# Attention contexts with tokens in partitions and denominators as a 33rd value column, in a kernel of gated cross-attention and a mixture of experts, with a new loop order

## The edit

The mix now takes 128x128 blocks of the fp32 probabilities as stationary operand and the values of one head, widened by a column of ones (33 columns), as moving operand: 12 matmuls for a group of heads in place of 16. The result has tokens in partitions, and the 33rd column of each of 8 pieces is the denominator. VectorE takes the reciprocal of 128x8, multiplies with it broadcast along 32 columns, and TensorE turns the result back (two fp32 128x128 transposes, `context_turn`) into the same bank of PSUM, from which ScalarE and VectorE make high and low part. The values' tile grows by the columns of ones, which GpSimd sets once.

The low part of the third weight chunk of each sequence goes from GpSimd to VectorE (`weight_low`), and ScalarE no longer writes a scaled copy of that chunk. The order of calls is new on all engines: k is projected and stacked before q; the turns and logits of b-2 come later in the step; the second layernorm's `norm` of b-2 is at the middle of step b where that of b-1 was at its end; `v_mul(b+1)` comes before the second transposed scores and `o_mul(b-1)` last. ScalarE's order (not shown) follows that of the others: `split_chunk(b - 1, 2)` near the start of the step, `qk_high` of k before that of q, `v_out(b + 1)` within step b, and `x2_high` and `x2_turn_out` of b-2. Behind the loop, both remaining output projections are placed ahead of the first expert block's products; before they were behind the first product and within the third block. The late routing begins one block earlier (`LATE_TOP, LATE_TABLE` from 6, 13 to 5, 12).

```diff
@@ -39,6 +39,8 @@
 HG = H // 4
 EPS = 1e-5
 WS = 16.0
+VW = HD + 1
+VPAD = 2 * TT * H
 MASKED = -1.0e30
 NEVER = -3.0e38
 
...
@@ -127,7 +129,7 @@
         y_raw = [carve(region_a, KT * T) for _ in range(2)]
         q_stack.append(stacked())
         k_stack.append(stacked())
-        v_sb = [carve(region_a, TT * D).rearrange("p (t d) -> p t d", t=TT) for _ in range(2)]
+        v_sb = [carve(region_a, TT * H * VW).rearrange("p (t h w) -> p t h w", t=TT, h=H) for _ in range(2)]
         probs = [carve(region_a, 3 * 4 * P).rearrange("p (s h t) -> p s h t", s=3, h=4) for _ in range(HG)]
 
         region_q = sb("region_q", [P, 3 * KT * T], F32)
...
@@ -278,6 +279,14 @@
             if g == 1 and isinstance(b, int) and b >= B - 2:
                 return pb if final(b) else pa
             return uden_bank
+
+        def token_rows_of(b, g):
+
+            return uden(b, g)[:, 0:TT * 4 * VW].rearrange("p (c w) -> p c w", w=VW)
+
+        def turned_context(b, g):
+
+            return uden(b, g)[:, 0:T]
 
         def attn_out(b):
 
...
@@ -369,30 +381,32 @@
                 if has(b):
                     shift(b, 0, q)
                 if has(b - 2):
-                    row_store(b - 2)
-                if has(b - 1) and has(b):
-                    sp.wait_ge(wlo_done, b * WC)
-                    load_chunk(b * WC + 2, 2)
+                    results(b - 2)
                 if has(b + 2):
                     sp.wait_ge(yT_done, b + 1)
                     sp.dma_start(y_raw[q], y[bass.ds(b + 2, 1)].rearrange("a p n -> (a p) n"),
                                  ).then_inc(y_in[q], 16)
-                if has(b):
-                    shift(b, 1, q)
-                if final(b):
-                    return
                 if has(b + 1):
+                    sp.wait_ge(wlo_p, b * 2 + 1)
+                    load_chunk(b * WC + 3, 0)
                     if begun(b * HG):
                         sp.wait_ge(t_mm, b * HG)
                     sp.sem_inc(stood_alone, 1)
-                    stack(0, q_stack[1 - q], b + 1, 1 - q)
-                    stack(1, k_stack[1 - q], b + 1, 1 - q)
-                    sp.wait_ge(wlo_done, b * WC + 1)
-                    load_chunk(b * WC + 3, 0)
-                    sp.wait_ge(wlo_done, b * WC + 2)
+                    stack(1, HI, (0, 1), b + 1, 1 - q)
+                if has(b):
+                    shift(b, 1, q)
+                if has(b + 1):
+                    stack(1, LO, (2,), b + 1, 1 - q)
+                    stack(0, HI, (0, 2), b + 1, 1 - q)
+                    stack(0, LO, (1,), b + 1, 1 - q)
+                if has(b - 1):
+                    sp.wait_ge(wlo_v, b)
+                    load_chunk(b * WC + 2, 2)
+                if has(b - 2):
+                    row_store(b - 2)
+                if has(b + 1):
+                    sp.wait_ge(wlo_p, b * 2 + 2)
                     load_chunk(b * WC + 4, 1)
-                if has(b - 1):
-                    results(b - 1)
 
             steps(sp, step)
 
@@ -445,7 +459,7 @@
             def split_chunk(b, buf):
                 act.wait_ge(w_in[buf], (b + 1) * 16)
                 raw = region_w[:, buf * WE:(buf + 1) * WE]
-                if final(b) and buf > 0:
+                if buf == 2 or (final(b) and buf == 1):
                     act.activation(w_hl[HI][:, bass.ds((b * WC + buf) * WE, WE)], raw, ACT.Copy,
                                    scale=WS).then_inc(whi_done, 1)
                     return
...
@@ -490,10 +505,10 @@
                                scale=float(HD) ** -0.5 / (WS * WS)).then_inc(exp_done, 1)
 
             def ctx_high(b, g):
-                act.wait_ge(umul_done, b * HG + g + 1)
+                act.wait_ge(ct_mm, b * HG + g + 1)
                 if begun(b):
                     act.wait_ge(o_mm, b)
-                act.activation(ctx_hl[HI][:, g, :], ctx32[g][:, :], ACT.Identity,
+                act.activation(ctx_hl[HI][:, g, :], turned_context(b, g), ACT.Identity,
                                bias=bc[:, 2, g:g + 1]).then_inc(ctxhi_done, 1)
 
             def x2_high(b):
...
@@ -682,21 +708,21 @@
             def step(b, q, r):
                 if has(b + 1):
                     y_low(b + 1, 1 - q)
+                if has(b - 2):
+                    rstd(b - 2, var2, ve2, rs2, rstd2)
+                if final(b):
+                    x2_low(b - 2)
                 if has(b):
                     w_low(b, 0)
+                if has(b - 2) and not final(b):
+                    x2_low(b - 2)
                 if has(b) and not final(b):
                     w_low(b, 1)
+                if has(b):
                     add_bo(b)
                 if has(b + 2):
                     rstd(b + 2, var1, ve1, rs1, rstd1)
-                if has(b - 1) and not final(b):
-                    rstd(b - 1, var2, ve2, rs2, rstd2)
-                if has(b + 2):
                     x_low(b + 2)
-                if has(b - 1) and not final(b):
-                    x2_low(b - 1)
-                if has(b) and not final(b):
-                    w_low(b, 2)
 
             steps(pool, step)
 
...
@@ -853,19 +878,24 @@
                 elif g == 1 and isinstance(b, int) and b == B - 2:
                     pe.wait_ge(v_done, B)
                 elif final(b):
-                    pe.wait_ge(umul_done, (B - 2) * HG + 1)
+                    pe.wait_ge(ctx_done, (B - 2) * HG + 1)
                 elif begun(b * HG + g):
-                    pe.wait_ge(umul_done, b * HG + g)
-                for tk, w, col in ((0, T, 0), (1, P, P)):
-                    for part in range(2):
-                        for h in range(4):
-                            left = onesf[:, :] if part else v_sb[q][:, tk, (4 * g + h) * HD:(4 * g + h + 1) * HD]
-                            p = probs[g][:, 0:2, h, :] if tk == 0 else probs[g][:, 2:3, h, :]
-                            o = uden(b, g)[32 * h:32 * h + 32, part * T + col:part * T + col + w]
-                            mm = pe.matmul(o.rearrange("p (s t) -> p s t", t=P), left, p,
-                                           start=(tk == 0 and part == 0), stop=True,
-                                           skip_group_check=True)
+                    pe.wait_ge(ctx_done, b * HG + g)
+                rows_out = token_rows_of(b, g)
+                for tq in range(TT):
+                    for h in range(4):
+                        for tk in range(tq + 1):
+                            mm = pe.matmul(rows_out[:, tq * 4 + h, :], probs[g][:, tq + tk, h, :],
+                                           v_sb[q][:, tk, 4 * g + h, :], start=(tq == 0 and h == 0),
+                                           stop=True, skip_group_check=True)
                 mm.then_inc(pv_mm, 1)
+
+            def context_turn(b, g):
+                pe.wait_ge(umul_done, b * HG + g + 1)
+                for t in range(TT):
+                    mm = pe.transpose(turned_context(b, g)[:, t * P:(t + 1) * P], ctx32[g][:, t * P:(t + 1) * P],
+                                      cst[:, C_ID:C_ID + P])
+                mm.then_inc(ct_mm, 1)
 
             def o_mul(b):
                 pe.wait_ge(ctx_done, (b + 1) * HG)
...
@@ -938,38 +968,43 @@
                     mix(b - 1, 0, 1 - q)
                 if has(b + 1):
                     x_turn(b + 1)
+                if final(b):
+                    r_turn(b - 2)
                 if has(b):
                     shift_turn(b, 0)
                     pe.wait_ge(max_done, b * HG + 1)
                     scores(b, 1, q)
-                if has(b - 2) and has(b):
+                if has(b + 1):
+                    k_mul(b + 1)
+                if has(b - 1):
+                    context_turn(b - 1, 0)
+                if has(b + 1):
+                    q_mul(b + 1)
+                if final(b):
+                    r_mul(b - 2)
+                if has(b):
+                    shift_turn(b, 1)
+                    pe.wait_ge(max_done, b * HG + 2)
+                    pe.wait_ge(shift_in[0], (b + 1) * 16)
+                    scores_t(b, 0, q)
+                if has(b - 2) and not final(b):
                     r_turn(b - 2)
                 if has(b - 1):
                     mix(b - 1, 1, 1 - q)
-                if has(b - 2) and not has(b):
-                    r_turn(b - 2)
                 if has(b + 1):
-                    q_mul(b + 1)
-                if has(b - 2) and not final(b - 1):
+                    v_mul(b + 1)
+                if has(b - 1) and not final(b):
+                    context_turn(b - 1, 1)
+                if has(b - 2) and not final(b):
                     r_mul(b - 2)
-                if has(b):
-                    shift_turn(b, 1)
-                if has(b + 1):
-                    k_mul(b + 1)
-                if has(b):
-                    pe.wait_ge(max_done, b * HG + 2)
-                    pe.wait_ge(shift_in[0], (b + 1) * 16)
-                    scores_t(b, 0, q)
```

(179 more changed lines are left out.)

54 lines of the change are left out of this document (27 added, 27 removed).

## What the kernel has to compute

```python
# B=8 sequences of T=256 tokens, D=256, H=8 heads of HD=32; E=8 experts, F=512, K=2
x = x + tanh(g_xattn[0]) * xattn(layernorm(x), ctx_1024, Wq, bq, Wk, bk, Wv, bv, Wo, bo)
x = x + tanh(g_ffn[0]) * moe(layernorm(x), Wg, W1, b1, W2, b2, W3, b3)

def xattn(x, y, ...):
    q, k, v = heads(x @ Wq.T + bq), heads(y @ Wk.T + bk), heads(y @ Wv.T + bv)
    logits = einsum('bhqd,bhkd->bhqk', q, k) / sqrt(HD) + causal
    attn = softmax(logits)
    ctx = einsum('bhqk,bhkd->bhqd', attn, v)        # the part that is computed in another way
    return merge_heads(ctx) @ Wo.T + bo

def moe(x, ...):                                    # 4096 (token, expert) pairs
    topv, topi = top_k(x @ Wg.T, 2)
    h = silu(x @ W1[e].T + b1[e]) * (x @ W2[e].T + b2[e])
    return sum over the two experts of softmax(topv) * (h @ W3[e].T + b3[e])
```

## Baseline

| | |
|---|---|
| time, median of 3 runs | 390.96 us (389.72 to 391.44) |
| profiled execution, its own time | 387.13 us |
| its span | 385.2 us |
| TensorE matmuls busy | 308.5 us (80%) |
| VectorE busy | 276.0 us (72%) |
| ScalarE busy | 204.0 us (53%) |
| GpSimd busy | 206.1 us (53%) |

### Profiler output for the unedited kernel

One profiled execution on the slowest core, in us unless ns is written; L12 is line 12 of the kernel. 1 busy time (PEld: TensorE's weight loads), 2 busy tenths in 40 slices (PEclk: granted clock), 3 DMA queues, 4 the chain that ended last, 5 costly groups with the idle time before them and its releaser, 6 DMA issues. The chain is left out here.

```text
span 385.2 us, 8837 instructions
## 1 busy us (share of the span) xinstructions
PE 308.5 (80%) x2870; PEld 216.9 (56%) x2892; DVE 276.0 (72%) x605; ACT 204.0 (53%) x334; POOL 206.1 (53%) x162
## 2 busy tenths in 40 slices
PE   0667779797887887616999999999999999999710
PEld 0445557575665675403566666666666666666510
DVE  3645789787989887896976989966666666666610
ACT  3346779777977878403355655444444444444310
POOL 6125749575957676105355556545555565555331
PEclk9958999989999999875999999999999999999985
DMA  7965555837474667872134324324433223233210
GB/s 254 271 188 106 187 158 174 218 113 219 140 189 151 188 151 222 282 272 56 57 84 83 58 37 63 59 43 59 61 63 58 48 44 57 47 55 48 30 14 0
DMA packets 29253, 44.35 MB, mean 115 GB/s; under 512 B 6592, under 2 KB 23104, under 8 KB 28832
## 3 DMA queue, kind: packets, MB, share of 16 engines
q1 hardware_dynamic: 21728, 34.38, 30.0%
q0 software_dynamic: 7488, 9.48, 15.3%
HBM read 29.06 MB, written 9.37 MB: 100 GB/s over the span
## 5 line engine op out<-in xcount | busy, mean ns | idle before, releaser
L781 PE MATMUL ps<-ffn_w_hi,xn 128*128 x312 | 100.3, 383 | 0.3 <-ACT xn L590 0.3
L736 POOL DMA_INDIRECT out<-y_out,scatter_rows x24 | 38.3, 1597 | 40.6 <-issue 19.8
L781 PE MATMUL ps<-ffn_w_lo,xn 128*128 x156 | 59.8, 384 | 0.0
L726 POOL DMA_INDIRECT region_x<-token_rows,gather_rows x39 | 40.3, 1034 | 35.1 <-DMA token_rows<-region_q 13.7
L781 PE MATMUL ps<-ffn_w_hi,region_w 128*128 x312 | 57.5, 273 | 2.0 <-DVE region_w L1536 1.5
L655 POOL TENSOR_TENSOR ffn_w_lo<-region_w,ffn_w_hi 128x1024 f32 (+1 forms) x22 | 47.3, 2156 | 10.1 <-ACT region_w L453 10.0
L1523 DVE SCALAR_TENSOR_TENSOR region_w<-ps,region_a 128x512 f32<-128x512 f32 x78 | 50.2, 686 | 0.3 <-issue 0.3
L781 PEld LDWEIGHTS ps<-ffn_w_hi,xn 128*128 128x128 f16 x312 | 30.9, 99 | 33.9 <-issue 2.2
L584 ACT ACTIVATE region_w<-ps 128x512 f16<-128x512 f32 x39 | 23.3, 596 | 48.1 <-PE ps L1024 48.1
L781 PE MATMUL ps<-ffn_w_lo,region_w 128*128 x156 | 42.5, 273 | 0.0
L1519 DVE COPY slot_gate<-region_x 128x1 f32 x39 | 6.0, 153 | 48.7 <-PE ps L781 48.3
(11 more groups left out here) (171 smaller groups left out, 705.9 us busy)
## 6 DMA issues: line engine op xcount, KB each, us to landing
region_w<-in_wffn SPq DMA_DIRECT2D x24, 512.0 KB, 4.3
region_a<-region_q SPq DMA_DIRECT2D x48, 128.0 KB, 3.4
region_a<-in_bffn SPq DMA_DIRECT2D x2, 1920.0 KB, 7.4
region_a<-in_y SPq DMA_DIRECT2D x8, 256.0 KB, 3.7
out<-region_x SPq DMA_DIRECT2D x8, 256.0 KB, 4.9
token_rows<-x2h SPq DMA_DIRECT2D x8, 256.0 KB
region_x<-in_x SPq DMA_DIRECT2D x1, 1792.0 KB, 10.3
region_a<-in_bffn SPq DMA_DIRECT2D x1, 1280.0 KB, 6.3
```

The lines of the kernel that those rows point to most:

```text
L726: pool.indirect_dma_start(xg[q], None, table, bass.IndirectOffsetOnAxis(ap=idx_g[:, i:i + 1], axis=0),).then_inc(xg_in[q], 16)
L736: pool.indirect_dma_start(out_flat[0:known, :], bass.IndirectOffsetOnAxis(ap=idx_s[:, i:i + 1], axis=0), yo[place(i)], None, bounds_check= ...
L781: mm = pe.matmul(dst, left(a, k), right(c, k), start=(n == 0), stop=(n == 3 * kts - 1))
```

## Forecast, written ahead of the run

No engine was taken as full; a step waits for a ring of VectorE's late q and k low parts and their stacking DMAs. Loop -6 us and passage behind it -2.5 sum to -8.5: 382.5 us, range 373 to 391.

## Timing with the edit

The kernel now needs 5.2% more time.

The changed kernel takes 409.67 us (median of four runs, 408.93 to 413.20) against 391.04 us (389.72 to 391.44) for the kernel before: ratio 1.0515, 95% interval 1.0473 to 1.0557, so about 5% slower. Where the executions of one kernel fall into a faster group and a slower one at a lower granted clock, the faster ones are compared. The profiled execution took 408.99 us with a span of 407.2 us, against 385.2 us before.

The account below looks back on a forecast made before the run.

Parts of the forecast that it names:

- The price of the mix: TensorE in the attention loop: twelve matmuls with fp32 stationaries, each perhaps two passes, take 1.3 to 2.6 us; two turns add 0.3.
- The passage to the experts: Behind the loop: two output projections move into TensorE's 7.3 us wait for the first gather, four reciprocals go; -2.5 us.
- The length of a step: Attention loop: two steps take 30 us, so a step is 15 us, with TensorE busy 12.0 of it.
- -0.8 us a step: Attention loop: a step comes to about 14.2 us, -0.8 in each of eight, -6 in all.
- The reciprocal: VectorE in the loop: 1.75 us, twice a step; eight columns should cost about a tenth, so VectorE gives up 3.2 us.
- VectorE's busy time: Attention loop: reciprocals give up 3.2 us, one weight low part adds 1.2 to perhaps 2; net about -1.5 us a step.
- the 9.2 us of waiting for the stacked operands: First scores in the loop wait 9.2 us for late stacking DMAs of q and k low parts; most should go.
- the new order: Attention loop: k before q starts the stacking earlier, so most of the 9.2 us wait of the first scores should go.
- The strongest way to the slow side: TensorE: fp32 weight loads don't overlap, passes over 0.11 us, step about 15.6 us, time about 394 us; slower by over 0.5%: 0.12.

## Afterwards

### Why the prediction was wrong

The prediction was 382.5 us (373 to 391), 2% faster; the measured time is 409.67 us, 5% slower.

**The main cause.** With the probabilities stationary in fp32, each of the 12 products of a mix is two passes with a load of 128 fp32 columns each, 0.11 us apart (2.82 us for 24), against 1.5 us for the whole mix before. With probabilities and values in fp16, and all else as changed, a mix took 0.46 us and the kernel 389.7 us against 409.7: the fp32 mix is worth 20 us, the whole loss. These 20 us are of two kinds. The larger is TensorE's clock: with 64 columns in place of 33 streamed through each pass a mix took the same 2.84 us, the granted clock stayed at 1.00 (2.4 GHz) from 50 to 175 us, and the kernel took 396.7 us, against 409.7; that is 12 to 13 us for the clock. (Two more executions were granted 0.91 of the clock over the span in place of 0.94, and took 404.7 and 406.5 us.) The rest, 7 to 8 us by difference, is the length of the passes, with what low clock was left in either kernel: the first fall, at 41 us, stayed with 64 columns, and the fp16 kernel has a low clock behind the loop. So this split is an estimate. The Trainium skill, "TensorE: Matmul & The Clock Gate", section "Weight-path perf modes — Fast Weight Load (FWL) and DoubleRow", has the fast load of weights on for 128 columns where the type is not fp32. The trace agrees with that: passes are 0.11 us apart in fp32, and 0.025 us in fp16 (12 within 0.46 us, 0.18 of it the last one's own length).

**The clock.** The prediction left it out, and this is the step that failed by most. The changed kernel has the clock at 0.5 (1.2 GHz) for 11, 7 and 33 us, while TensorE is counted busy for 11, 7 and 29.5 us of these, so idle time alone doesn't hold it down. By rows of 1 us, it fell at 40.7 and 136.3 us, 0.3 and 1.2 us into a mix, with a wait of 2.2 and 1.1 us ahead of the scores before it, and at 160.2 us, in a wait of 2.4 us behind a mix. The loop's whole loss of 11.8 us lies in the two steps with the first two falls (22.8 and 23.4 us, against 17.0 and 17.3 before). At half clock a mix takes 5.2 us, so the mix lengthens itself. Adding 12 matmuls of 128 bf16 columns to each of 8 mixes, pure extra work, made the kernel 8.7 us faster in three of four executions (400.94 against 409.67), and the stretch from 160 to 195 us then ran at 0.80 in place of 0.51; the fourth had the low clock and took 410.35 us. The Trainium skill, same page, section "What's actually happening", says that the clock has two levels and is set by how busy TensorE has been; the trace agrees on the levels, and shows besides that a stretch which the profile counts as wholly busy can be granted the lower one.

**The price of the mix.** The prediction took 1.3 to 2.6 us for the new mix, from fp32 turns 0.11 us apart, and went on with about the middle. Measured, the next operation of TensorE starts 2.65 us behind the start of a mix at the full clock (116.99 to 119.64 us; 1.44 us before), the upper end of the range. The fp32 turns were the only rows with an fp32 load of 128 columns, and nothing in them spoke for half their distance: the term should have stood at its upper end.

**The passage to the experts.** The prediction counted -2.5 us there, from reciprocals that go and projections moved into the wait for the gather. It was +12.9 us. Counted from the last step's first maxima, the last mix was over 15.9 us later before (147.4 to 163.3) and 27.6 us later after (158.9 to 186.5), with its three last mixes at half clock; with 64 columns and the clock at 1.00 it was 16.9 us, and the whole passage 40.2 us, against 48.4 after and 35.5 before. So about 8 of the 12.9 us are the slow clock. The first gather then waits for the DMA `token_rows<-region_q`: SyncE issues it right behind the last mix (163.8 before, 186.9 after), because a load of biases ahead of it waits for that mix, and GpSimd gathers at 173.2 and 195.7. The token table stands behind the mixes as well, on TensorE, but is out at 187.1 us, long before that DMA has landed. The cheap fp16 mix didn't win the whole passage back: it was 39.9 us, 4.4 more than before, and why was not tried. The expert stretch behind it did get shorter, by 2.4 us, with the projections moved out of it.

**The length of a step.** The prediction said that two steps take 30 us. A step is 17.8 us (first maxima at 94.54, 111.99 and 130.06 us before). The 30 us were the width of the window that was read, and no count of steps. With the right length TensorE had 14.2 us of work in a step (23.95 of 30), and has 16.7 after (27.98 of 30). The measured step of the changed kernel at the full clock is 17.9 us (99.83, 117.50, 135.53), the same as before, with TensorE nearly full; with 64 columns and the clock at 1.00 it was 17.9 too. So in the middle of the loop, at the full clock, the change costs nothing and gains nothing, where the prediction had -0.8 us a step.

**What was right, and worth nothing.** The reciprocal did fall to about an eighth (0.21 us from 1.75), VectorE's busy time fell by 1.9 us a step where 1.5 was forecast (63.4 to 55.7 us in four steps), and the 9.2 us of waiting for the stacked operands went away. But that wait was not the bound I took it for: even with the cheap fp16 mix the step was 17.0 us against 17.8, and TensorE then waited for VectorE's maxima and contexts and ScalarE's exponentials in its place (7.7, 3.8 and 2.9 us between 60 and 130 us). I took the largest wait for the thing that sets the step, where several chains of nearly one length run side by side.

**The order.** The prediction counted on the new order as a gain. With the contexts of before it costs 17 us (408.3 us), of which 1 to 2 us came back when the third low part went back to GpSimd (406.0 us, the ranges overlap); VectorE is busy 27 to 28.5 of 30 us and the step is 20.2 us. With the new contexts in the old order the kernel takes 436.9 us at best. So each half needs the other, and it is the fp32 form of the mix that keeps the pair from paying. The strongest way to the slow side was named in the prediction (weight loads that don't overlap, passes over 0.11 us, TensorE full), with 394 us: right in kind, and too small by 16 us because it held the length of the passes and not the clock nor the chain behind the loop.

What stays open: why the loop with a cheap mix is only 0.8 us a step faster, though VectorE has 1.4 us less to do in each (63.4 to 58.0 us in four steps); and why VectorE's operations are longer in the new order. With the contexts of before and the low part on GpSimd they add 2.5 us to VectorE's step (the normalisations take 0.66 us in place of 0.41, the contexts' low parts 1.22 in place of 0.88), about what the step grew by; in the fp16 kernel the normalisations take 0.66 us as well.

### What to carry to other kernels

Before turning a product around, price it by its stationary: an fp32 operand of 128 columns with few columns streamed was 24 loads 0.11 us apart here, and the engine that was relieved had not been the only bound. Look at what the new instructions do to the granted clock, and at which link of a serial chain waits for them, a DMA in another engine's order too: here the clock alone was 12 to 13 us, in a loss of 19. And measure the length of a step from a marker that recurs, never from a window's width.

### What the runs showed that I had not expected

TensorE counted as busy for 29.5 of 33 us was granted 0.50 of its clock; the same 24 passes with 64 columns in place of 33 took 2.84 us in place of 2.82, and the clock then stayed at 1.00 for 125 us. Matmuls whose results nobody uses made the kernel 8.7 us faster in three executions of four. A product with an fp32 stationary of 128 columns costs 0.22 us (two passes), one with an fp16 stationary 0.025 us: nine times as much, where the number of passes is only twice as large.
